# A recurrent attention layer and a ternary MLP on eight cores: the down projection of eleven of the sixteen chunk pairs as seven block products, in two parts

## The chip, the cores and the metric

The kernel runs on one Trainium2 chip, on all eight cores, each with one of the eight sequences of the batch; the cores exchange nothing. The metric is the device time in microseconds (us) of the slowest core. TensorE is called PE here, VectorE DVE, ScalarE ACT, GpSimd POOL and SyncE SP; SP issues nearly all transfers of the stages spoken of here.

## The reference, cut to what matters

```python
x = _layernorm(x + hla(x, W_q, W_k, W_v, W_o))            # recurrent attention, 4096 tokens x 1024
# the MLP, with INNER = 4096:
def _bitlinear(x, w):                                     # int8-like activations, ternary weights
    return einsum('bsi,oi->bso', _act_quant(x), _weight_quant(w))
gate = silu(_bitlinear(x, w_gate))
up = _bitlinear(x, w_up)
x = _layernorm(x + _bitlinear(gate * up, w_down))         # _act_quant scales each row by its maximum
```

`_act_quant` rounds a row to integers of at most 127 in size after scaling it by its own maximum, so `gate * up` of a row must be complete before the row can be rounded. `_weight_quant` gives each weight one of three values. Both fit exactly into small floating types, and so do small sums of them, which is what makes block products with sums of blocks exact.

## The kernel before, in words

A core first runs the attention for 32 chunks of 128 tokens, while it rounds the weights of the MLP (fp8; gate and up stay in SBUF as `wgs` and `wus`, down goes to `w8_hbm`). Then it runs the MLP for 16 pairs of chunks, n = 0 to 15; chunk k of a pair is 0 or 1. The time in question is that of the MLP.

For a pair n from 2 on, gate and up are computed in eight pieces p of 512 columns. The 2 by 2 by 2 blocks of a piece, eight block products in the plain way, are done as seven, `p1` to `p7`, each of four matmuls of 512 columns. In a piece p PE runs, in this order, p1, p5, p4 of piece p-1, p6, p2, p3 of piece p-1, p7: 28 matmuls. Their results sit in PSUM banks a, b, c, e of two sets. Around them, for each piece: ACT copies bank a to b after p1 (`copy_b`, L1497) and bank e to `ht` after p5 (`copy_q`, L1503); DVE adds into bank c after p6 (`add_c`, L1167), which p7 and p3 wait for; DVE adds after p7 (`add_d`, L1175), which p4 waits for; ACT takes silu of chunk 0 after p2 and of chunk 1 after p4 (L1470, L1489); DVE multiplies chunk 0 after p3 (`mul0`, L1152) and POOL chunk 1 (`mul1`, L588). `h_max` (L1187) takes the maximum of 1024 columns of `ht`, `h_scales` (L1196 to L1207) makes the scale of a chunk from four of them.

Then `down(n - 1, n)` (L928) multiplies the rounded `ht` of the pair before, transposed in `hqT`, by the down weights, which come from `w8_hbm` in eight pieces of 512 KB through four buffers `ring`: 128 matmuls in a row, with p4 and p3 of the last piece let in after the fourth and the eighth. Under these 128 matmuls everything else of the pair's end is done: the last `add_d`, `mul0` and `h_max`, the scales, the scaling by ACT (`h_scale`, L1510, eight of 1024 columns), the rounding by DVE (`h_round`, L1215, into four buffers `hq`), the transposition by DMA (`h_T`, L407), the sums of the next pair's input (`x_sums`, L1120 to L1128), and the ring loads. The results of `down` are added to the residual at the start of the next pair (`residual`, L1225, four times 512 columns), then `stats`, `normalise` and the store of y. `x_scales` (L1099 to L1108), `x_scale` and `x_round` (L1113) prepare the input of the next pair.

Each engine's list is written out by hand, and each engine runs its own in order: an instruction that waits for a semaphore holds up all behind it. SP's list, too: a transfer behind one that waits is not issued.

## Time and profile before

| what | us |
| --- | --- |
| median of 3 runs | 1955.18 (1953.63 to 1961.12) |
| the profiled execution, its own time | 1952.95 |
| span of its slowest core (core 4) | 1951.4 |
| spans of all eight cores | 1943.2 to 1951.4 |
| PE busy in the span | 1877.7 (96%) |
| DVE busy | 1211.8 (62%) |
| ACT busy | 946.1 (48%) |
| POOL busy | 378.9 (19%) |

The mean granted clock of PE is between 0.985 and 0.990 of full speed on every core. The durations of matmuls in the trace are those of one matmul from start to end (379 ns), while in a row one starts every 0.216 us; so PE's pace is read from starts, not from durations.

### The profile page before, as it was taken

To read this page: it belongs to the slowest core of one execution; us is meant where nothing else is said; L and a number is where in the kernel's file an instruction comes from. 1 tells how busy PE (TensorE), PEld (TensorE's weight loads), DVE (VectorE), ACT (ScalarE), POOL (GpSimd) and SP (SyncE) were. 2 spreads that over 40 slices of the span, in tenths; PEclk is the share of its full clock that TensorE was granted. 3 is DMA by queue.
4 is the path that set the end of the run, shared out by engine and by line. 5 is a ranking of instruction groups with operands and counts; after the bars stand their busy time and mean duration, and the time that the engine had idled before them with its cause. 6 is when DMAs were issued, how large, how long until landed. Compare 5 with 4: busy or idle time off the path is not lost.

```text
span 1951.4 us, 40446 instructions; the slowest of 8 cores (1943.2 to 1951.4 us)
## 1 busy us (share of the span) xinstructions
PE 1877.7 (96%) x14882; PEld 1026.5 (53%) x14882; DVE 1211.8 (62%) x1836; ACT 946.1 (48%) x1261; POOL 378.9 (19%) x476
## 2 busy tenths in 40 slices
PE   5899999999999889999999999999999999999997
PEld 5576777777676434444444444444444444444443
DVE  0465656878787759965655655655656556556553
ACT  1566676677677533343534444444435344434340
POOL 2011112332121174111110211211111102112110
PEclk9899999999999989999999999999999999999998
DMA  9989888788776533346356265364473562653636
GB/s 147 256 235 297 246 271 263 225 236 261 213 217 195 158 111 68 97 119 162 96 153 151 77 168 126 101 168 119 119 162 99 151 147 81 163 136 96 156 94 167
DMA packets 245857, 317.38 MB, mean 163 GB/s; under 512 B 176928, under 2 KB 185248, under 8 KB 241568
## 3 DMA queue, kind: packets, MB, share of 16 engines
q1 hardware_dynamic: 210720, 193.14, 37.5%
q0 software_dynamic: 34944, 121.65, 23.9%
q8 instruction: 123, 2.02, 0.4%
q14 instruction: 70, 0.57, 0.1%
HBM read 251.82 MB, written 37.75 MB: 148 GB/s over the span
## 4 chain that ended last, share of the span: by engine, by line
PE 91%; DMA 4%; DVE 2%; issue 2%; ACT 0%; SPq 0%; POOL 0%; DVEq 0%; POOLq 0%; ACTq 0%
PE pb L836 24%; PE pb L928 16%; PE pb L652 12%; PE pS L836 7%; PE pb L665 5%; PE pb L766 5%; PE pb L776 4%; PE pD L928 3%; PE pS L928 3%; PE pD L836 2%; PE pb L699 2%; PE pb L895 1%; DMA s1x<-s_hbm 1%; PE pb L742 1%; DMA wq_sb<-wq 1%
## 5 line engine op out<-in xcount | busy, mean ns | idle before, releaser
L928 PE MATMUL pb<-ring,hqT 128*128 128x512 fp8e4 x1408 | 390.9, 379 | 0.0
L588 POOL TENSOR_TENSOR ht<-ht,hq 128x512 f32<-128x512 f32 x112 | 141.9, 1267 | 477.3 <-ACT hq L1489 477.3
L836 PE MATMUL pb<-wgs,xA 128*128 128x512 fp8e4 x896 | 229.9, 379 | 0.0
L928 PEld LDWEIGHTS pb<-ring,hqT 128*128 128x128 f16 x1408 | 137.8, 98 | 166.9 <-issue 3.1
L1510 ACT ACTIVATE ht<-ht,cons,qm 128x1024 f32<-128x1024 f32 x128 | 148.6, 1230 | 96.1 <-DVE qm L1207 89.6
L1152 DVE TENSOR_TENSOR ht<-pb,ht 128x512 f32<-128x512 f32 x128 | 88.3, 691 | 140.9 <-ACT ht L1470 97.2
L836 PE MATMUL pb<-wus,xS 128*128 128x512 fp8e4 x672 | 172.5, 379 | 0.0
L1470 ACT ACTIVATE ht<-pb,cons,xsc 128x512 f32<-128x512 f32 x128 | 99.5, 777 | 140.4 <-PE pb L836 103.2
L1215 DVE TENSOR_SCALAR hq<-ht 128x1024 f16<-128x1024 f32 x128 | 87.6, 695 | 116.2 <-DMA hqT<-hq 85.1
L1187 DVE TENSOR_REDUCE amp<-ht 128x1 f32<-128x1024 f32 x128 | 154.9, 1210 | 2.1 <-issue 0.2
L652 PE MATMUL pb<-xTb,wq_sb 128*128 128x128 bf16 x2048 | 125.6, 225 | 23.5 <-DMA wq_sb<-wq 19.6
L836 PEld LDWEIGHTS pb<-wgs,xA 128*128 128x128 f16 x896 | 87.6, 98 | 105.7
L652 PEld LDWEIGHTS pb<-xTb,wq_sb 128*128 128x128 bf16 x2048 | 120.5, 101 | 26.7 <-issue 24.1
L652 PE MATMUL pb<-xTb,wk_sb 128*128 128x128 bf16 x2048 | 122.0, 221 | 6.4 <-issue 6.4
L652 PEld LDWEIGHTS pb<-xTb,wk_sb 128*128 128x128 bf16 x2048 | 116.2, 99 | 10.1 <-issue 7.1
L1077 DVE TENSOR_TENSOR x_c<-x_c,pb 128x512 f32<-128x512 f32 x64 | 43.4, 687 | 124.7 <-PE pb L766 124.7
L836 PE MATMUL pS<-wT,xA 128*128 128x512 fp8e4 x448 | 114.9, 379 | 2.2 <-DVE pb L1167 1.0
L665 PE MATMUL pb<-wv_sb,xTb 128*128 128x512 bf16 x512 | 116.9, 382 | 0.0
L836 PE MATMUL pb<-wT,xA 128*128 128x512 fp8e4 x448 | 114.9, 379 | 1.6 <-DVE pb L1167 0.4
L766 PE MATMUL pb<-wo_sb,oT 128*128 128x512 bf16 x512 | 115.7, 379 | 0.0
L1497 ACT COPY pb<-pb 128x512 f32<-128x512 f32 x56 | 31.9, 570 | 161.3 <-PE pb L836 161.3
L1497 ACT COPY pS<-pb 128x512 f32<-128x512 f32 x56 | 31.9, 570 | 159.1 <-PE pb L836 159.1
(180 smaller groups left out, 3137.8 us busy)
## 6 DMA issues: line engine op xcount, KB each, us to landing
ring<-w_hbm SPq DMA_DIRECT2D x128, 512.0 KB, 4.4
x_c<-x SPq DMA_DIRECT2D x32, 512.0 KB, 8.0
s_hbm<-x_c SPq DMA_DIRECT2D x32, 512.0 KB, 6.9
...
```

Source lines behind the costliest of these rows:

```text
L588: eng.tensor_tensor(hsl, hsl, gsc[p % 2], ALU.mult).then_inc(p_m1, 1)
L652: mm = eng.matmul(b[:, pp * 128:(pp + 1) * 128], w_sb[:, ic * D + p * 128:ic * D + (p + 1) * 128], xTb[c // 2 % 2][:, ic * 256 + xo:ic * 2 ...
L665: mm = eng.matmul(b[:], xTb[c // 2 % 2][:, ic * 256 + xo:ic * 256 + xo + 128], wv_sb[:, ic * D + r * 512:ic * D + r * 512 + 512], start=(i ...
L766: mm = eng.matmul(b[:], oT[:, p * 128:(p + 1) * 128], wo_sb[:, p * D + r * 512:p * D + r * 512 + 512], start=(p == 0), stop=(p == 7))
L776: mm = eng.matmul(bank[:], xa[:, ic * 128:(ic + 1) * 128], wsb[:, co:co + 512], start=(ic == 0), stop=(ic == 7))
L836: mm = eng.matmul(bank[:], xo[:, x0 + ic * 128:x0 + (ic + 1) * 128], wsb[:, w0 + ic * step:w0 + ic * step + 512], start=first and ic == 0, ...
L928: mm = eng.matmul(bk[r][:], hqT[k][:, kt * 128:(kt + 1) * 128], ring[l % 4][:, wo_:wo_ + 512], start=(kt == 0), stop=(kt == 31))
L1152: eng.tensor_tensor(hsl, up[:], hsl, ALU.mult).then_inc(v_m0, 1)
L1187: eng.reduce_max(amp[:, 4 * k + j:4 * k + j + 1], ht[k][:, j * 1024:(j + 1) * 1024], axis=AX.X, apply_absolute_value=True).then_inc(v_am, 1)
L1215: eng.tensor_scalar(hq[g % 4][:], ht[k][:, j * 1024:(j + 1) * 1024], -MAGIC, None, ALU.add).then_inc(v_q2, 1)
L1470: eng.activation(ht[0][:, p * 512:(p + 1) * 512], gate[:], AF.Silu, bias=CZERO, scale=xsc[:, 2 * (c % 4):2 * (c % 4) + 1]).then_inc(s_g0, 1)
L1510: eng.activation(hsl, hsl, AF.Identity, bias=CMAGIC, scale=qm[:, k:k + 1]).then_inc(s_q1, 1)
```

## The change

The down product of pairs m = 4 to 14 (`y_is_seven`) is done as seven block products too, and every down product is cut in two parts, one for each half of the 4096 inner columns. Part 0 stands behind piece 3 of the next pair's gate and up, part 1 behind piece 7 (pair 0 keeps both in one place, and the last pair has `down_last`). A part is seven products of eight matmuls (`y_product`), where a plain part has 64 matmuls (`down_part`). Between them stand p4 and p3 of the piece before, and p1 of the next piece; the seventh product comes behind p5 of the next piece. The weights of these products are `w8_hbm`, now in another layout, and `wt_hbm`, which holds sums of blocks that POOL makes in sixteen steps (`y_blocks`), three ahead of pair 2 and the rest between its products in pairs 2 to 4. The loads of the ring become fourteen for such a pair instead of eight. The sums of blocks of `hqT` are four f16 additions of 1024 columns on DVE in a part (`y_sums_1`, `y_sum_2`, `y_sum_4`). ACT copies one bank to another twice in a part (`copy_ya`, `copy_yc`), and DVE adds to the residual six times in a part (four times in a plain one).

The roundings of pieces j = 1 to 3 go to the gate and up of the next pair, behind `mul0` of its pieces 1 to 3, and `hq` has two buffers instead of four; `gsc` has one instead of two. `h_T` goes ahead of the stores of y in SP's list. The sets of banks follow `set_of(p)`. `h_max`, `x_scales` and `x_round` stand at other places.

```diff
+def y_is_seven(m):
+
+    return MW <= m < NP - 1
...
+def set_of(p):
+
+    return p % 2 if p < 4 else (p + 1) % 2
...
-        hq = [E2(nc.sbuf_tensor(f"hq{i}", [C, 1024], F16)) for i in range(4)]
+        hq = [E2(nc.sbuf_tensor(f"hq{i}", [C, 1024], F16)) for i in range(2)]
+        yS = E2(nc.sbuf_tensor("yS", [128, D], F16))
+        gsc = E2(nc.sbuf_tensor("gsc", [C, 512], F32))
...
+                for a in rest[1:]:
+                    ring_load(*a)
+                for k in (1, 0):
+                    h_T(n, k, 0)
+                ring_load(n, 0, 0)
+                for k in (1, 0):
+                    h_T(n, k, 1)
+                for i in range(1, 4):
+                    ring_load(n, 0, i)
...
                 if n + 2 < NP:
                     load(2 * n + 4)
...
+                for k in (1, 0):
+                    h_T(n, k, 2)
                 for k in range(2):
                     y_store(m, k)
+                for k in (1, 0):
+                    h_T(n, k, 3)
+                for k in range(2):
+                    r2_load(n, k)
+                if y_is_seven(n):
+                    for i in range(4, 7):
+                        ring_load(n, 0, i)
+                for i in range(4):
+                    ring_load(n, 1, i)
...
+            def down_part(m, part, n, p):
+
+                q = 8 * n + p - 1
+                bk = SETS[part]
+                y_free(q, False)
+                y_block(m, part, 0, bk, q, True, True, (lambda: p4(n, p),))
+                y_block(m, part, 1, bk, q, True, True, (lambda: p3(n, p),))
...
+                y_product(m, part, 0, bk["a"], hT(0, j), True)
+                p4(n, p)
+                e.wait_ge(v_yS, 4 * z + 1)
+                y_product(m, part, 1, bk["e"], yS, True)
+                p3(n, p)
+                e.wait_ge(s_ya, z + 1)
+                y_product(m, part, 2, bk["a"], hT(0, j + 1), False)
+                e.wait_ge(v_yS, 4 * z + 3)
+                y_product(m, part, 3, bk["b"], yS, False)
+                if p == 3:
+                    p1(n, 4)
+                elif n + 1 < NP:
+                    p1(n + 1, 0)
+                e.wait_ge(s_yc, z + 1)
+                y_product(m, part, 4, bk["b"], hT(1, j), False)
+                e.wait_ge(v_yS, 4 * z + 4)
+                y_product(m, part, 5, bk["c"], hT(0, j + 1), False)
+
+            def down_seven_end(m, part):
+                e.wait_ge(v_dn, DNFIRST[m, part] + 4 - part)
+                y_product(m, part, 6, SETS[part]["b"], hT(1, 2 * part + 1), False)
...
             def h_round(n, k, j):
                 g = place(n, k, j)
                 e.wait_ge(s_q1, g + 1)
-                if g >= 4:
-                    e.wait_ge(d_hT[(g - 4) % 8], 16 * ((g - 4) // 8 + 1))
...
+                if g >= 2:
+                    n2, k2, j2 = piece_at(g - 2)
+                    e.wait_ge(d_hT[2 * j2 + k2], 16 * (n2 + 1))
...
+                    if p not in (0, 4):
+                        mul0(n, p - 1)
+                    if p in (1, 2, 3):
+                        h_round(m, 1, p)
+                        h_round(m, 0, p)
+                    if p == 5:
+                        h_max(n, 1, 1)
+                    if p == 6 and n + 1 < NP:
+                        x_scales(2 * n + 3)
+                    if p == 7:
+                        if n + 1 < NP:
+                            x_round(2 * n + 3)
+                        h_max(n, 1, 2)
+                add_d(n, 7)
+                mul0(n, 7)
+                h_max(n, 0, 3)
+                if seven:
+                    y_sum_2(m, 1)
+                h_max(n, 1, 3)
+                h_scales(n, 1)
+                h_scales(n, 0)
...
+                if seven:
+                    copy_ya(m, 1)
+                silu1(n, 7)
+                h_scale(n, 1, 0)
+                if seven:
+                    copy_yc(m, 1, n)
```

DVE, from `add_c` of piece 7 to the scales of chunk 1, where the down product begins; before (L1167 is `add_c`, L1152 `mul0`, L1175 `add_d`, L1187 `h_max`, L1196 to L1207 `h_scales`):

```order
L1167 TENSOR_TENSOR pb<-pS,ht 128x512 [waits s_q,t_p6]
L1152 TENSOR_TENSOR ht<-pb,ht 128x512 [waits s_g0,t_u0]
L1175 TENSOR_TENSOR ht<-pS,ht 128x512 [waits t_p7]
L1187 TENSOR_REDUCE amp<-ht 128x1 [waits p_m1]
L1152 TENSOR_TENSOR ht<-pb,ht 128x512 [waits s_g0,t_u0]
L1187 TENSOR_REDUCE amp<-ht 128x1 [waits v_m0]
L1196 TENSOR_REDUCE hsc<-amp 128x1 [waits v_am]
```

The same stretch in the changed kernel (L1349 is `add_c`, L1332 `mul0`, L1289 `x_round`, L1369 `h_max`, L1357 `add_d`, L1468 `y_sum_2`, L1378 the first of `h_scales`):

```order
L1349 TENSOR_TENSOR pb<-pb,ht 128x512 [waits s_q,t_p6]
L1332 TENSOR_TENSOR ht<-pb,ht 128x512 [waits s_g0,t_u0]
L1289 TENSOR_SCALAR xq<-s1x 128x1024 [waits s_xq1]
L1369 TENSOR_REDUCE amp<-ht 128x1 [waits p_m1]
L1357 TENSOR_TENSOR ht<-pb,ht 128x512 [waits t_p7]
L1332 TENSOR_TENSOR ht<-pb,ht 128x512 [waits s_g0,t_u0]
L1369 TENSOR_REDUCE amp<-ht 128x1 [waits v_m0]
L1468 TENSOR_TENSOR yS<-yS,hqT 128x1024 [waits t_dr,v_yS]
L1369 TENSOR_REDUCE amp<-ht 128x1 [waits p_m1]
L1378 TENSOR_REDUCE hsc<-amp 128x1 [waits v_am]
```

`x_round` and an `h_max` now stand between `mul0` of piece 6 and `add_d` of piece 7, and `y_sum_2` behind `mul0` of piece 7 and an `h_max`.

DVE in the first pieces of a pair, from `add_c` of piece 1 to `add_d` of piece 2, before (L1242 is `normalise`, L1099 to L1108 `x_scales`):

```order
L1167 TENSOR_TENSOR pb<-pS,ht 128x512 [waits s_q,t_p6]
L1152 TENSOR_TENSOR ht<-pb,ht 128x512 [waits s_g0,t_u0]
L1175 TENSOR_TENSOR ht<-pS,ht 128x512 [waits t_p7]
L1242 TENSOR_SCALAR r2t<-r2t,bnmvb,rstd 128x1024 [waits p_rs]
L1099 TENSOR_REDUCE xsc<-s1x 128x1 [waits d_s1l]
```

The same place in the changed kernel (L1398 is `h_round`, L1492 `normalise`):

```order
L1349 TENSOR_TENSOR pb<-pS,ht 128x512 [waits s_q,t_p6]
L1332 TENSOR_TENSOR ht<-pb,ht 128x512 [waits s_g0,t_u0]
L1398 TENSOR_SCALAR hq<-ht 128x1024 [waits s_q1,d_hT1]
L1398 TENSOR_SCALAR hq<-ht 128x1024 [waits s_q1,d_hT0]
L1357 TENSOR_TENSOR ht<-pS,ht 128x512 [waits t_p7]
L1492 TENSOR_SCALAR r2t<-r2t,bnmvb,rstd 128x1024 [waits p_rs] x2
L1349 TENSOR_TENSOR pb<-pb,ht 128x512 [waits s_q,t_p6]
L1332 TENSOR_TENSOR ht<-pb,ht 128x512 [waits s_g0,t_u0]
L1398 TENSOR_SCALAR hq<-ht 128x1024 [waits s_q1,d_hT3]
L1398 TENSOR_SCALAR hq<-ht 128x1024 [waits s_q1,d_hT2]
L1357 TENSOR_TENSOR ht<-pb,ht 128x512 [waits t_p7]
```

Two roundings now stand between a `mul0` and the `add_d` behind it.

ACT at the end of a pair, before (L1489 is silu of chunk 1, L1470 of chunk 0, L1510 `h_scale`, L1497 `copy_b` of the next pair, L1503 `copy_q`):

```order
L1489 ACTIVATE hq<-pb,cons,xsc 128x512 [waits t_g1,p_m1]
L1470 ACTIVATE ht<-pb,cons,xsc 128x512 [waits t_g0]
L1489 ACTIVATE hq<-pS,cons,xsc 128x512 [waits t_g1,p_m1]
L1510 ACTIVATE ht<-ht,cons,qm 128x1024 [waits v_hs] x2
L1510 ACTIVATE ht<-ht,cons,qm 128x1024 x6
L1497 COPY pS<-pb 128x512 [waits t_p1]
L1503 COPY ht<-pD 128x512 [waits t_p5,v_q2]
```

ACT at the same end, with the down product's second part, in the changed kernel (L1808 is `copy_ya`, L1787 silu of chunk 1, L1821 `h_scale`, L1815 `copy_yc`, L1795 `copy_b` of the next pair):

```order
L1808 COPY pS<-pb 128x512 [waits t_dr]
L1787 ACTIVATE gsc<-pb,cons,xsc 128x512 [waits t_g1,p_m1]
L1821 ACTIVATE ht<-ht,cons,qm 128x1024 [waits v_hs]
L1815 COPY pb<-pS 128x512 [waits t_dr,v_m0]
L1795 COPY pb<-pb 128x512 [waits t_p1]
```

Before, the eight `h_scale` stood in a row here and no copy of a bank was among them; now `copy_yc` stands behind the first `h_scale`, which waits for `h_scales`.

## Rows read from the trace of the kernel before

**Rows 1.** Stretches of the MLP: us, busy of PE, PEld, DVE, ACT, POOL, clock, DMA share, GB/s
```profile
807.60:1908.60 1101.00, 1097.21 (x5057) 491.57 (x5056) 650.45 (x1084) 472.05 (x594) 163.56 (x168) 1.00 0.53 131
1908.60:1951.40 42.80, 29.71 (x130) 12.58 (x127) 14.77 (x24) 0.00 (x0) 3.51 (x8) 0.87 0.55 161
```

**Rows 2.** Timeline, piece 7 into the down product: start, us, engine line op [idle before]
```profile
1339.92 1.03 PE L836 MATMUL pb<-wus,xS 128*128 128x512 fp8e4 x4
...
1340.78 1.03 PE L836 MATMUL pS<-wT,xA 128*128 128x512 fp8e4 x4
1341.05 0.69 DVE L1152 TENSOR_TENSOR ht<-pb,ht 128x512 f32<-128x512 f32 x1 [1.03 <-ACT ht L1470]
...
1341.64 1.03 PE L928 MATMUL pb<-ring,hqT 128*128 128x512 fp8e4 x4
1341.91 0.69 DVE L1175 TENSOR_TENSOR ht<-pS,ht 128x512 f32<-128x512 f32 x1 [0.17 <-PE pS L836]
...
1342.75 1.02 PE L836 MATMUL pS<-wT,xA 128*128 128x512 fp8e4 x4
```

**Rows 3.** Timeline, the start of the next pair
```profile
1371.93 2.73 DVE L1225 SCALAR_TENSOR_TENSOR r2t<-pb,hsc,r2t 128x512 f32<-128x512 f32 x4 [5.16 <-PE pb L928]
...
1373.93 1.03 PE L836 MATMUL pb<-wgs,xA 128*128 128x512 fp8e4 x4
1374.57 0.69 DVE L1167 TENSOR_TENSOR pb<-pS,ht 128x512 f32<-128x512 f32 x1
...
1375.41 1.02 PE L836 MATMUL pS<-wT,xA 128*128 128x512 fp8e4 x4 [0.45 <-DVE pb L1167]
...
1376.74 0.67 DVE L1175 TENSOR_TENSOR ht<-pS,ht 128x512 f32<-128x512 f32 x1
```

**Rows 4.** Timeline, last maxima, scales and first scaling of a pair
```profile
1345.61 0.69 DVE L1152 TENSOR_TENSOR ht<-pb,ht 128x512 f32<-128x512 f32 x1 [1.88 <-PE pb L836]
1346.40 1.22 DVE L1187 TENSOR_REDUCE amp<-ht 128x1 f32<-128x1024 f32 x1
...
1347.73 0.16 DVE L1196 TENSOR_REDUCE hsc<-amp 128x1 f32<-128x4 f32 x1
...
1349.02 1.24 ACT L1510 ACTIVATE ht<-ht,cons,qm 128x1024 f32<-128x1024 f32 x1 [4.31 <-DVE qm L1207]
```

**Rows 5.** Groups by line, whole span: xcount, busy us, mean ns, idle before
```profile
L1215 DVE TENSOR_SCALAR hq<-ht 128x1024 f16<-128x1024 f32 x128 | 87.6, 695 | 116.2 <-DMA hqT<-hq 85.1 <-ACT ht L1510 30.1
...
L1497 ACT COPY pb<-pb 128x512 f32<-128x512 f32 x56 | 31.9, 570 | 161.3 <-PE pb L836 161.3
...
L1128 DVE TENSOR_TENSOR xS<-xA,xS 128x512 f16<-128x512 f16 x14 | 6.0, 425 | 1.5
```

**Rows 6.** Timeline, an x_scales from its first operation to the next add_c
```profile
1325.52 1.21 DVE L1099 TENSOR_REDUCE xsc<-s1x 128x1 f32<-128x1024 f32 x1
...
1327.31 0.69 DVE L1167 TENSOR_TENSOR pb<-pS,ht 128x512 f32<-128x512 f32 x1
```

**Rows 7.** SP's queue under the down product, then landing of L407 and DMA share of another
```profile
1435.00 5.04 SPq L407 DMA_TRANSPOSE hqT<-hq  x2
1440.14 1.68 SPq L392 DMA_DIRECT2D ring<-w_hbm  x2
1441.91 5.04 SPq L407 DMA_TRANSPOSE hqT<-hq  x2
...
DMA to landing us min/median/max: 3.7/5.6/6.6
...
1352.00:1378.00 26.00, 25.55 (x119) 11.32 (x118) 12.01 (x23) 9.99 (x11) 0.79 (x2) 1.00 0.99 214
```

**Rows 8.** Timeline, a POOL addition of fp8 and a DVE rounding beside it
```profile
737.43 2.00 POOL L567 TENSOR_TENSOR wT<-wgs,wT 128x1024 fp8e4<-128x1024 fp8e4 x1 [1.22 <-DVE wT L1135]
...
737.81 2.17 DVE L1113 TENSOR_SCALAR xq<-s1x 128x1024 f16<-128x1024 f32 x1
```

**Rows 9.** PE behind waits: timeline at the end, and that stretch's clock
```profile
1926.97 1.87 PE L895 MATMUL pb<-ring,hqT 128*128 128x512 fp8e4 x4 [2.57 <-DMA ring<-w_hbm]
...
1926.00:1932.00 6.00, 4.87 (x15) 1.71 (x16) 1.11 (x2) 0.00 (x0) 0.00 (x0) 0.72 0.60 233
```

More of the change, by code:

```diff
@@ L279, in build_program, with hT @@
         r2t = [E2(nc.sbuf_tensor(f"r2t{i}", [C, D], F32)) for i in range(2)]
-        gsc = [hq[i].ap().bitcast(F32) for i in range(2)]
+        def hT(k, j):
+            return hqT[k][:, j * 1024:(j + 1) * 1024]
         ones = p0lo.ap().bitcast(F32)[:, 0:128]
@@ L1390, in vector @@
+            if y_is_seven(NP - 2):
+                y_add_b(NP - 2, 1)
+            for j in range(1, 4):
+                for k in (1, 0):
+                    h_round(NP - 1, k, j)
             for k in range(2):
```

583 lines of the change are left out of this document (386 added, 197 removed).

## The prediction

> **What bounds the kernel now.** Read first the table by stretches. From the first down product to the last, 5056 matmuls (128 and 14 times 352) take 1101.0 us, PE is busy for 1097.2 of them, and its clock is full [rows 1]. Then the pace: in the timeline four matmuls start every 0.86 us, 0.216 each [rows 2], so 5056 need 1092.1 us. Only 8.9 us are lost in 14 pairs, 0.64 a pair. PE bounds the MLP, and every matmul taken out is worth 0.216 us as long as nobody makes PE wait. The second thing to see is how little room the other engines have at two places, although DVE is busy for only 59% of the stretch (650.5 of 1101.0, [rows 1]). In the timeline p3 of a piece ends 0.86 before its last product does; `mul0` starts at 1341.05, 0.27 after p3's end at 1340.78, and `add_d` at 1341.91, 0.27 after p7's end at 1341.64 [rows 2]. `add_d` takes 0.69, and PE needs about 0.15 more to start on it (`add_c` ends at 1375.26, PE starts at 1375.41 [rows 3]). Within the pieces p4 stands behind p1 and p5, 1.73 after p7's end. So `add_d` may start 0.89 after p7's end and does so at 0.27: it can be 0.62 late, and 0.17 of DVE's time is free between the two. What stands between `mul0` and `add_d` may take about 0.8 us; anything longer stops PE. In the kernel before nothing stands there.
>
> **The change part by part.** *Matmuls.* A seven-product pair needs 112 matmuls for the down product instead of 128. Eleven pairs save 176, at 0.216 that is 38.0 us. All else is a cost. I write D for the start of the down product, and use that a DVE operation behind another that has what it needs starts about 0.08 before that one ends (four additions of some 0.74 take 2.73, [rows 3]).
>
> *Work between mul0 and add_d.* `mul0` starts 0.59 before the piece's end [rows 2], and takes 0.61 to the next start. In pieces 1, 2 and 3 two roundings follow, 0.695 each [rows 5], 1.22 in a row: `add_d` starts 1.22 after the end, plus 0.69 and 0.15 is 2.06, against 1.73. PE waits 0.33, three times: 1.0. Behind piece 5 an `h_max`, 1.21 like the maximum in [rows 6], gives 1.99 against 1.73: 0.26. Behind piece 6 `x_scales`, 1.79 from its start to the next operation's [rows 6], gives 2.65: 0.92. Behind piece 7 `x_round` and an `h_max`, together 1.73, give 2.59 against 1.73 (p4 stands behind the first down product of eight matmuls): 0.86. At the pair's start `add_d` comes 2.17 behind `add_c` with `stats` between [rows 3]; the added `y_add_b` makes it about 3.0: 0.41. Sum 3.45.
>
> *y_sum_2 behind mul0 and h_max, second part.* Its product, the fourth, has only the third (1.73) between it and p3. The chain from p3's end: 0.27; `mul0` to an `h_max` that needs it, 0.79 (1345.61 to 1346.40, [rows 4]); `h_max` 1.13; `y_sum_2`; 0.15. The trace shows no f16 addition of 1024 columns. One of 512 takes 0.425 [rows 5], so it lies between that and twice that; I take 0.69, which is what the rounding of 1024 columns into f16 takes [rows 5]. Chain 3.03, wait 1.30 (1.03 to 1.46).
>
> *copy_yc behind h_scale, second part.* The fifth product may overwrite bank b once ACT has copied it, and ACT's list has `h_scale` ahead of the copy, which needs the scales, which need the last maximum. From the start of `y_sum_2`: 0.60, `h_max` and the step to the scales 1.32, from the first scale operation to `h_scale` 1.29 (1347.73 to 1349.02, [rows 4]), `h_scale` 1.15, copy 0.57 [rows 5], 0.15: 5.08. PE has the fourth product and p1 after a start that lies 0.84 behind that of `y_sum_2`, 3.43 in all: wait 1.65.
>
> *Small ones.* In pieces 0 and 4 p7 has only p2 between it and p6, while `add_c` needs 0.27 + 0.69 + 0.15: 0.26 each, 0.52 (the kernel before pays for this in piece 0 alone; it is in its 0.64, PE's wait of 0.45 there [rows 3]). `copy_yc` of the first part: 0.12. The other sums, the six additions of each part and both `copy_ya` fall into times in which PE has more than one product ahead, and cost nothing; if that cover goes they cost their own 0.6 to 0.7 each.
>
> Together 3.45 + 1.30 + 1.65 + 0.52 + 0.12 = 7.0 us of waits in a seven-product pair.
>
> *Transfers.* Two ring loads and two transpositions fill 6.91 us of a queue that is 99% busy (1435.00 to 1441.91, [rows 7]), so one of each is 3.45. A pair has six more ring loads. In themselves they fit, but SP's list puts three of them and a load of s1 ahead of the transpositions of j = 2, and the roundings of j = 3 now wait for these, with two buffers instead of four, ahead of `add_d` and so of p4. Those transpositions are issued at 0.8 and 2.2 into piece 3. With the median landing of 5.6 the second is there at 7.8, where the rounding would start at 7.0: 0.9 more wait (rounded up; with the shortest landing, 3.7, none). If the queue empties strictly in order, four transpositions and four loads from 0.8 into piece 2 are 13.8, 1.5 later than by that landing, and the fifth ring load of the first part comes about 1.0 late too: 3.4. I take 0.9, the median row, and keep 0 and 3.4.
>
> So a seven-product pair waits 7.0 + 0.9 - 0.64 = 7.3 us more than before. Eleven of them: 80.
>
> *Plain pairs.* Pairs 2 to 4 have the same lists with `down_part`, where p4 stands behind four matmuls (0.86) and not eight: the waits are 0.66 (two pieces), 2.06 - 0.86 = 1.2 at the first part, 2.59 - 0.86 = 1.73 at the second, 0.26, 0.92, 0.52 and 1.1 at the start (two additions there instead of one), 6.4 less 0.64: 5.7 each, 17 in all.
>
> *Beginning and end.* The rounding in pair 0 waits for a transposition behind seven loads: 0 to 6, I take 2. The last pair's eight roundings had a down product of 27.6 us over them and now have half, with transpositions through two buffers: 0 to 10, I take 5, next to the 2.6 us that PE waits for the ring there now [rows 9]. POOL's block sums, 64 additions of fp8 of 512 columns between the products of pairs 2 to 4: a rounding on DVE took 2.17 beside a POOL addition and not 0.70 [rows 5, 8]. Sixteen such meetings of up to 1.0 each, half of the 2.00 of POOL's 1024 columns, bound it at 16, with 0 below; most fall into DVE's free time, and I take 1. The Trainium skill, "SBUF — State Buffer" (section "SBUF: two separate sides"), says that DVE and GpSimd take their shared port pair as an exclusive lock for a whole instruction and that the loser blocks fully; rows 8 agree, with 2.17 for 0.70. By that rule every rounding or f16 addition that meets one of POOL's would wait its full rest, and this sum would be nearer to the 16 than to the 1. Together 8.
>
> Sum: -38 + 80 + 17 + 8 = +67 us on the profiled execution's own 1953 (its span is 1951.4, and 1.6 lie around it): 2020. The median of the runs shown is 2.2 above that execution, so I say 2022.
>
> **The rivals.** *Faster: the adds are not what PE waits for.* Place: p4 behind `add_d`, and the fourth and fifth products. If DVE's lists fall into time that PE leaves anyway, 38 us come off less the 8 and what little is left: 1920 to 1925. For it: DVE has over 40% idle. Against: the room is 0.8 us at a place [rows 2], and the lists put 1.2 to 1.8 there. It decides where a seven-product pair waits for less than 3.45 + 0.64 = 4.1 us, plain pairs aside.
>
> *Half the waits*: the maxima and scales are short enough, or the chain over `copy_yc` is broken by something I misread. The 80 becomes about 40: 1982.
>
> *Slower still: the queue.* Transpositions strictly in order, 3.4 and not 0.9 a pair: +28, 2050.
>
> *The clock.* After a wait of 2.57 four matmuls took 1.87 where 1.03 is the rule, and the stretch had 0.72 of the clock [rows 9]; a wait of 0.45 did nothing [rows 3]. If the waits of 1.3 and 1.65 cost as much as that one did, 0.84 each, it is 11 times 1.7, +19: 2041. For it: they lie between. Against: the stretch with 8.9 us of short waits has a clock of 1.00 [rows 1].
>
> *It does not do what it says*: products not fewer. The order of PE shows 112 for 128, so no chance is kept.
>
> **How the numbers follow.** The forecast (2000 to 2040) 0.48; queue or clock (2040 to 2080) 0.20; half the waits (1965 to 2000) 0.14; between that and no change (from 1945) 0.07, of which 0.04 within 0.5%; faster 0.11. Half a per cent, some 10 us, is what a measurement of this kernel can tell from no change. Slower by more than that: 0.48 + 0.20 + 0.14 + 0.03 = 0.85; within 0.04; faster 0.11. The range that leaves out at most 2 in 10 runs from 1962 to 2070.
>
> **What would show it.** In the changed profile: fewer matmuls by 176; PE waiting for the DVE line of `add_d` at p4, 0.3 to 0.9 at a time, most behind pieces 6 and 7; PE waiting 1.3 for the line of `y_sum_2` and 1.6 for ACT's `copy_yc` in every second part; DVE waiting for `hqT<-hq` ahead of `add_d` in piece 3; the pair's period near 80 us where it is 76.7 now (352 times 0.216 and 0.64). Wrong if `add_d` starts within 0.9 of p7's end everywhere, or if PE's waits from pair 5 on sum to less than 4.1 a pair.

## The result and the profile after

The changed kernel takes 2087.9 us (median of 4 runs, 2086.1 to 2103.6) where the kernel before takes 1958.2 beside it: a ratio of 1.0695, interval 1.0667 to 1.0722. It is slower, as forecast, by 130 us and not by 67, and lies outside the range of 1962 to 2070. From here on a time is the median without the executions that a lower granted clock on half of the chip made longer (in e5 0.91 to 0.95 instead of 0.98), while the expectations name medians of all (2101.5 in them is 2090.2 here, 2018.0 is 2016.8, 1960.8 is 1959.1).

The profile shows where. I cut each profiled execution at the rows in which POOL starts the normalisation of a pair's first chunk, which stand at the same place of every pair. Here are two of them in the kernel after (start, duration, engine, line, operation), the one of pair 5 and the one of pair 15:

```profile
1118.16 0.22 POOL L678 TENSOR_SCALAR rstd<-bnmvb 128x1 f32<-128x1 f32 x1 [18.93 <-DVE bnmvb L1487]
...
1966.39 0.22 POOL L678 TENSOR_SCALAR rstd<-bnmvb 128x1 f32<-128x1 f32 x1 [17.98 <-DVE bnmvb L1487]
```

Ten pairs lie between them, 848.2 us, 84.8 each (on the other cores of that execution 826.5 to 842.3). In the same way for the slowest core of each kernel that is spoken of below (us; the span is the sum):

| kernel | to pair 2 | pairs 2-4 | pairs 5-14 | pair 15 | its down product | span |
|---|---|---|---|---|---|---|
| before | 840.5 | 229.9 | 767.2 | 76.0 | 37.8 | 1951.4 |
| after | 839.4 | 278.7 | 848.2 | 94.6 | 41.0 | 2102.0 |
| e1, roundings ahead | 839.4 | 258.1 | 825.4 | 92.3 | 37.7 | 2053.0 |
| e5, four buffers | 846.8 | 261.5 | 851.1 | 84.4 | 44.9 | 2088.7 |
| e12, e5 and the transfers spread | 844.0 | 255.7 | 801.9 | 82.9 | 33.2 | 2017.7 |
| e14, spread, two buffers | 844.4 | 263.7 | 801.9 | 91.8 | 28.0 | 2029.8 |
| e9, spread and both lists mended | 838.6 | 249.1 | 757.0 | 80.2 | 32.6 | 1957.5 |
| e15, as e9, no seven products | 838.6 | 241.0 | 800.2 | 82.5 | 38.2 | 2000.5 |
| e16, e9 with the border mended | 845.0 | 241.5 | 754.4 | 78.4 | 32.7 | 1952.0 |

The profiled execution of the kernel after is the longest of its four, 150.6 us over the one of before: 48.8 in the three plain pairs, 81.0 in the ten pairs, 18.6 in pair 15, 3.2 behind it, and nothing in the beginning. Of the first column little can be read: it differs by up to 8 us (838.6 to 846.8) between kernels of the table.

The answer of after to [rows 1] is one row for the ten pairs and one for the end (window, length, busy of PE, PEld, DVE, ACT and POOL, clock, DMA share, GB/s):

```profile
1118.00:1966.00 848.00, 757.04 (x3359) 323.02 (x3359) 552.00 (x920) 350.10 (x460) 116.88 (x120) 0.98 0.57 156
...
2040.00:2102.00 62.00, 35.62 (x140) 14.64 (x138) 19.24 (x31) 3.25 (x3) 3.51 (x8) 0.80 0.58 153
```

PE has its 3360 matmuls instead of 3520, and stands still for 91 of 848 us where it stood still for 3 of 767. What it waits for in pairs 5 to 15 (total us, times, longest):

```profile
PE pS L941 <- DVE ht L1357: 36.2, 31, 5.0
PE pS L1065 <- ACT pb L1815: 17.7, 11, 2.3
PE pS L1065 <- DVE yS L1468: 14.0, 11, 1.3
PE pb L1065 <- DMA ring<-wt_hbm: 11.8, 9, 2.7
PE pb L941 <- DVE ht L1357: 11.4, 31, 0.7
```

L1357 is `add_d`, L1468 `y_sum_2`, L1815 `copy_yc`. The places that the forecast worked out are in the timeline of the end of a pair:

```profile
1608.41 1.89 PE L1065 MATMUL pb<-ring,hqT 128*128 128x512 fp8e4 x8
1610.15 0.68 DVE L1357 TENSOR_TENSOR ht<-pb,ht 128x512 f32<-128x512 f32 x1
1610.98 1.02 PE L941 MATMUL pb<-wT,xA 128*128 128x512 fp8e4 x4 [0.68 <-DVE ht L1357]
...
1614.43 1.89 PE L1065 MATMUL pb<-ring,hqT 128*128 128x512 fp8e4 x8
1616.63 0.68 DVE L1468 TENSOR_TENSOR yS<-yS,hqT 128x1024 f16<-128x1024 f16 x1
1617.56 1.89 PE L1065 MATMUL pS<-ring,yS 128*128 128x512 fp8e4 x8 [1.25 <-DVE yS L1468]
...
1619.84 1.24 ACT L1821 ACTIVATE ht<-ht,cons,qm 128x1024 f32<-128x1024 f32 x1 [6.91 <-DVE hsc L1378]
1620.98 0.58 ACT L1815 COPY pb<-pS 128x512 f32<-128x512 f32 x1
...
1621.84 1.89 PE L1065 MATMUL pS<-ring,hqT 128*128 128x512 fp8e4 x8 [1.53 <-ACT pb L1815]
```

An end of PE is modelled 0.16 too late, so the loss is read from starts. Eight matmuls from 1608.41 take 1.73, so PE could go on at 1610.14 and does at 1610.98: 0.84 for a forecast of 0.86. In the same way `y_sum_2` costs 1617.56 - 1616.16 = 1.40 (1.30 forecast) and `copy_yc`, which ACT starts behind its `h_scale`, 1621.84 - 1620.15 = 1.69 (1.65).

What the forecast did not have is in a plain pair, at the end of piece 3:

```profile
941.71 1.50 SPq L441 DMA_DIRECT2D ring<-w_hbm  x3
...
945.33 8.21 SPq L455 DMA_TRANSPOSE hqT<-hq  x2
...
956.60 1.72 DVE L1398 TENSOR_SCALAR hq<-ht 128x1024 f16<-128x1024 f32 x2 [4.69 <-DMA hqT<-hq]
...
958.24 0.67 DVE L1357 TENSOR_TENSOR ht<-pS,ht 128x512 f32<-128x512 f32 x1
...
959.06 1.86 PE L941 MATMUL pS<-wT,xA 128*128 128x512 fp8e4 x4 [6.22 <-DVE ht L1357]
```

Behind three ring loads two transpositions stand 8.2 us in SP's queue, the roundings wait 4.69 for their landing, `add_d` stands behind them, PE waits 6.22, and the four matmuls after it take 1.86 where 1.02 is the rule: PE had gone to its lower level of the clock, 1.2 GHz instead of 2.4. At the end PE waits 13.8 for a ring load behind four transpositions:

```profile
2050.05 11.58 SPq L455 DMA_TRANSPOSE hqT<-hq  x4
2061.72 0.53 SPq L441 DMA_DIRECT2D ring<-w_hbm  x1
...
2078.40 16.53 PE L1055 MATMUL pb<-ring,hqT 128*128 128x512 fp8e4 x64 [13.76 <-DMA ring<-w_hbm]
```

And in two stretches of one pair of the kernel after, the DMA share (last but one column) is 0.89 and then 0.01:

```profile
1563.00:1595.00 32.00, 28.44 (x124) 12.12 (x123) 17.85 (x26) 8.52 (x13) 3.80 (x3) 0.95 0.89 241
1596.00:1608.00 12.00, 11.19 (x53) 4.78 (x51) 7.78 (x14) 6.56 (x9) 2.54 (x2) 1.00 0.01 1
```

### The profile page after: what moved, and what is told of

Same layout as the page of the kernel before. It is cut to its first block, busy times and chain, and to the rows that moved or that the text cites. A ratio compares the mean times of both kernels' runs of the same rounds, so it can differ in the third digit from the quotient of the medians.

```text
span 2102.0 us, 41058 instructions; the slowest of 8 cores (2058.7 to 2102.0 us)
## 1 busy us (share of the span) xinstructions
PE 1877.8 (89%) x14642; PEld 1002.6 (48%) x14706; DVE 1335.1 (64%) x2024; ACT 964.6 (46%) x1305; POOL 485.1 (23%) x572
## 4 chain that ended last, share of the span: by engine, by line
PE 63%; DMA 13%; DVE 11%; issue 7%; SPq 3%; ACT 2%; DVEq 0%; POOL 0%; ACTq 0%; POOLq 0%
PE pb L941 13%; PE pb L757 10%; DMA hqT<-hq 6%; PE pb L770 5%; PE pS L941 5%; PE pb L871 5%; PE pb L1065 4%; PE pb L1012 4%; PE pb L881 4%; DMA ring<-wt_hbm 2%; SPq L455 2%; PE pS L1065 2%; DVE ht L1357 2%; DMA wk_sb<-wk 2%; DVE hq L1398 2%
## 5 line engine op out<-in xcount | busy, mean ns | idle before, releaser
L690 POOL TENSOR_TENSOR ht<-ht,gsc 128x512 f32<-128x512 f32 x112 | 142.1, 1268 | 628.9 <-ACT gsc L1787 628.6
L941 PE MATMUL pb<-wgs,xA 128*128 128x512 fp8e4 x896 | 229.9, 379 | 1.7 <-DVE r2t L1406 1.7
L1821 ACT ACTIVATE ht<-ht,cons,qm 128x1024 f32<-128x1024 f32 x128 | 157.2, 1236 | 122.1 <-DVE hsc L1378 100.4
L1332 DVE TENSOR_TENSOR ht<-pb,ht 128x512 f32<-128x512 f32 x128 | 88.3, 690 | 183.8 <-ACT ht L1770 86.6
L1065 PE MATMUL pb<-ring,hqT 128*128 128x512 fp8e4 x704 | 168.5, 385 | 13.1 <-DMA ring<-wt_hbm 11.8
L941 PE MATMUL pS<-wT,xA 128*128 128x512 fp8e4 x448 | 120.4, 393 | 61.3 <-DVE ht L1357 58.7
L1369 DVE TENSOR_REDUCE amp<-ht 128x1 f32<-128x1024 f32 x128 | 154.7, 1210 | 1.8
L757 PE MATMUL pb<-xTb,wq_sb 128*128 128x128 bf16 x2048 | 123.9, 223 | 18.8 <-DMA wq_sb<-wq 18.6
L1398 DVE TENSOR_SCALAR hq<-ht 128x1024 f16<-128x1024 f32 x128 | 92.1, 747 | 67.6 <-DMA hqT<-hq 56.2
L1012 PE MATMUL pb<-ring,hqT 128*128 128x512 fp8e4 x416 | 125.2, 400 | 5.5 <-DMA ring<-w_hbm 5.4
L757 PEld LDWEIGHTS pb<-xTb,wq_sb 128*128 128x128 bf16 x2048 | 118.8, 100 | 21.8 <-issue 19.0
L1065 PEld LDWEIGHTS pb<-ring,hqT 128*128 128x128 f16 x704 | 68.8, 99 | 102.4 <-issue 25.4
L770 PE MATMUL pb<-wv_sb,xTb 128*128 128x512 bf16 x480 | 109.8, 381 | 2.0 <-issue 0.4
L871 PE MATMUL pb<-wo_sb,oT 128*128 128x512 bf16 x480 | 109.0, 379 | 1.7
L1406 DVE SCALAR_TENSOR_TENSOR r2t<-pb,hsc,r2t 128x512 f32<-128x512 f32 x108 | 78.7, 746 | 45.9 <-DMA r2t<-s_hbm 24.4
```

Source lines behind the costliest of these rows:

```text
L690: eng.tensor_tensor(hsl, hsl, gsc[:], ALU.mult).then_inc(p_m1, 1)
L757: mm = eng.matmul(b[:, pp * 128:(pp + 1) * 128], w_sb[:, ic * D + p * 128:ic * D + (p + 1) * 128], xTb[c // 2 % 2][:, ic * 256 + xo:ic * 2 ...
L770: mm = eng.matmul(b[:], xTb[c // 2 % 2][:, ic * 256 + xo:ic * 256 + xo + 128], wv_sb[:, ic * D + r * 512:ic * D + r * 512 + 512], start=(i ...
L871: mm = eng.matmul(b[:], oT[:, p * 128:(p + 1) * 128], wo_sb[:, p * D + r * 512:p * D + r * 512 + 512], start=(p == 0), stop=(p == 7))
L941: mm = eng.matmul(bank[:], xo[:, x0 + ic * 128:x0 + (ic + 1) * 128], wsb[:, w0 + ic * step:w0 + ic * step + 512], start=first and ic == 0, ...
L1012: mm = eng.matmul(bk["abce"[2 * (i // 2) + k]][:], hT(k, j)[:, t * 128:(t + 1) * 128], w[:, t * 512:(t + 1) * 512], start=begin and i % 2 ...
```

## The experiments

Two theories at the start. L: the places in the lists of DVE and ACT make the waits. T: the transfers come late, from one queue that carries six more ring loads a pair, and DVE, which waits for them, passes this on. Each time stands beside one of the kernel before in the same group (1950.7 us for e1 to e4, 1953.0 for e5 to e10, 1951.6 for e11 and e12, 1954.2 for e13 to e15, 1953.7 for e16), and the ratio, with its 95% interval, is to that. The edits are given in short, as the order of the calls; they are not the lines of the diff.

**e1, roundings and scales ahead of add_c.**

```
-add_c(n, p); mul0(n, p - 1); h_round(m, 1, p); h_round(m, 0, p); add_d(n, p)
+h_round(m, 1, p); h_round(m, 0, p); add_c(n, p); mul0(n, p - 1); add_d(n, p)
 (x_round and the maxima in the same way; x_scales from piece 6 to 5, an h_max from 5 to 6)
```

> DVE's work between mul0 and add_d goes ahead of add_c: the roundings of pieces 1 to 3, the maxima and x_round of pieces 5 to 7, x_scales from piece 6 to 5. If the order of DVE's list is what PE waits for: the waits for the line of add_d (79.8 us on the slowest core, 82 times, and 0.16 more each that the row does not count: 93) nearly go, and with them the time that the clock is down behind the long ones: 1985 to 2005 us. If the transfers are the cause: the roundings wait for the same transpositions ahead of add_c instead, only the 0.3 to 0.9 of each order wait goes (14 pairs by 2.8): 2045 to 2060.

Measured 2054.1 us, ratio 1.0524 (1.0502 to 1.0546): 33 us saved, not the 85 to 100 of theory L. The waits for `add_d` are down to 2.5 us, and `add_c` has taken their place:

```profile
PE pS L941 <- DVE pb L1349: 25.0, 22, 3.5
PE pb L941 <- DVE pb L1349: 20.3, 11, 3.0
```

Whichever add stands behind a rounding waits, because the rounding itself waits for a transposition (33.8 us of DVE's time, 22 times, up to 4.4). That is for T; the 33 us that did come off are for L.

**e2, the chain of y_sum_2 and copy_yc ahead.**

```
-mul0(n, 7); h_max(n, 0, 3); y_sum_2(m, 1); h_max(n, 1, 3); ...; y_sum_4(m, 1)
+y_sum_2(m, 1); mul0(n, 7); h_max(n, 0, 3); y_sum_4(m, 1); h_max(n, 1, 3); ...
-h_scale(n, 1, 0); copy_yc(m, 1, n)
+copy_yc(m, 1, n); h_scale(n, 1, 0)
```

> In the second part of a seven-product pair y_sum_2 stands ahead of mul0, y_sum_4 behind the h_max after it, and ACT's copy_yc ahead of h_scale. If the two waits are what the lists make them (14.0 and 17.7 us in 11 pairs, 0.16 more each time: 35), they go: 2045 to 2058. If another wait takes their place (the ring of the second part, or the products' other sums): 2070 to 2085.

Measured 2076.9 us, 1.0634 (1.0599 to 1.0670). Both waits are gone, and two others are there, 15.0 us for the line of the additions of y and 17.4 for the ring (11.8 in the kernel after). Right mechanism, but 11 us of 32 came through.

**e3, the second transpositions ahead of three ring loads and the load of x.**

```
+h_T(n, 1, 2); h_T(n, 0, 2)
 ring_load(n, 0, 1..3); load(2 * n + 4)
-h_T(n, 1, 2); h_T(n, 0, 2)
```

> SP issues the transpositions of j = 2 ahead of three ring loads and the load of s1. If the queue's order is what makes the roundings of piece 3 late: the waits of 5 and 6 us at its add_d fall to 0.5, 30 to 50 us go with the clock: 2040 to 2055. If DVE's list is the main cause: 5 to 20 go: 2070 to 2083. If the ring loads come too late instead: slower than 2088.

Measured 2137.4 us, 1.0953 (1.0917 to 1.0989), 50 us worse. The long waits of roundings are gone, and what was put behind is late: the ring loads, and the load of s1, for which DVE's `x_scales` now waits (53.5 us in the ten pairs) with `y_sum_2` (L1469) behind it:

```profile
PE pb L1066 <- DVE yS L1469: 36.5, 10, 5.6
PE pb L1066 <- DMA ring<-wt_hbm: 32.9, 10, 6.2
```

So 50 us hang on where two entries stand among four others.

**e4, no block sums on POOL and none of their transfers** (its seven products read blocks of the plain weights, so y is another).

```
-y_blocks(g)                                    (all sixteen)
-src, g = ((w8_hbm, 0), (wt_hbm, 2), ...)[i]
+src, g = ((w8_hbm, 0), (w8_hbm, 2), ...)[i]
```

> POOL's block sums and their transfers are left out; the seven products load ring pieces of the same size from w8_hbm instead, so y is not the reference's. If the block sums make pairs 2 to 4 take 92 us instead of the 82 that the lists alone give: 30 us less, 2055 to 2062, and ACT no longer waits for POOL's mul1 (59.9 us in these pairs). If these pairs are slow by their lists and transpositions alone: 2080 to 2088.

Measured 2088.3 us, 1.0692 (1.0664 to 1.0719): the same as the kernel after. A single meeting does cost. This is DVE's pair of roundings beside POOL's addition in the kernel after, 2.18 where 1.28 is the rule:

```profile
944.57 2.18 DVE L1398 TENSOR_SCALAR hq<-ht 128x1024 f16<-128x1024 f32 x2
...
944.74 1.46 POOL L668 TENSOR_TENSOR yS<-yS 128x512 fp8e4<-128x512 fp8e4 x1
```

The Trainium skill, "SBUF — State Buffer" (section "SBUF: two separate sides"), has the loser of the shared pair blocked for the whole instruction; the rows agree, with 0.90 lost on DVE, whose second rounding ends 0.55 behind POOL's addition. The time of the kernel does not show it: 64 such additions left out change nothing, so that the forecast's 1 us was nearer than its bound of 16.

**e5, four buffers for the rounded h** (the two buffers of the rounded x serve as third and fourth, with their waits).

```
-in_=hq[place(n, k, j) % 2][:]
+in_=(hq[1 - k] if j % 2 else xq[1 - k])[:]
```

> The kernel after, its rounded values of h in four buffers again instead of two: the third and fourth are the two buffers of the rounded x, which stand empty while h is rounded. The order of every engine and of SP's queue is left alone. Theory B (with two buffers a rounding waits until the transposition of the last but one has landed, and the adds behind it wait too): TensorE's waits for the second add (line 1357 of the kernel after) fall from 47.6 to about 30 us in pairs 5 to 15 and from 31.9 to about 12 in the three plain pairs, the end gets some 7 us shorter, together 2035 to 2055 us. Theory Q (SP's queue is full, and the landing of the transpositions and loads sets the time whatever the buffers): 2075 to 2090 us.

Measured 2090.2 us, 1.0722 (1.0684 to 1.0760): nothing gained. The waits for `add_d` (now L1365) did fall as theory B said, to 22.4 us in pairs 5 to 14 and to 15.7 in the plain pairs, and the plain pairs and the end (the last two columns of the table) got 17 and 6 us shorter. But in the ten pairs with seven products the waits for the ring took all of it, from 11.2 to 37.9:

```profile
PE pb L1071 <- DMA ring<-wt_hbm: 37.9, 10, 4.6
PE pS L1071 <- ACT pb L1835: 15.4, 10, 1.8
PE pS L1071 <- DVE yS L1488: 12.6, 10, 1.3
PE pb L947 <- DVE ht L1365: 11.3, 30, 0.7
PE pS L947 <- DVE ht L1365: 11.1, 30, 1.1
```

The transpositions are issued earlier, and the loads behind them come later. In these pairs theory B falls as a cause of the time; Q stands.

**e6, the cut in two parts alone**: `y_is_seven` returns False, no block sums.

> The kernel after with the cut in two parts alone: no pair takes seven block products, and GpSimd makes no block sums; all pairs go as pairs 2 to 4 do in the kernel after. It has 176 matmuls more (38.0 us at 0.216 us). If the plain pairs are slow of themselves (the three measured 90.3 us each against 83.6 of a pair with seven products), it takes about 2087 + 11 x 6.7 = 2160 us (2140 to 2180). If the three plain pairs are slow only by where they stand, behind the beginning, it is 38 us of matmuls less some 35 us of waits of the seven products, about 2090 us (2080 to 2105).

Measured 2123.4 us, 1.0875 (1.0852 to 1.0898), between the two. The ten pairs take 87.7 each against 84.8 with seven products and 76.7 before. So the cut in two parts costs 11 us a pair in this order of lists and transfers, and the seven products win back 3.

**e7, four buffers and DVE's work in both gaps of a piece.**

```
+h_round(m, 1, p)                          (p 1 to 3)
 h_max(n, 0, 1)
+h_max(n, 1, 1)                            (p 5)
 y_sums_1(m, 1)
+x_scales(2 * n + 3)                       (p 6)
 h_max(n, 0, 2)
+h_max(n, 1, 2)                            (p 7)
 add_c(n, p); mul0(n, p - 1)
 h_round(m, 0, p)                          (p 1 to 3, as before)
 x_round(2 * n + 3)                        (p 7, as before)
 add_d(n, p)
```

> Four buffers as in the run before it, and VectorE's work spread over both gaps of a piece: of the two roundings of pieces 1 to 3 one ahead of the first add and one behind it; both maxima of pieces 5 and 7, and the scales of x behind the block sums of piece 6, ahead of the first add; the rounding of x alone behind it. Theory L (the places in VectorE's list make the waits for the adds, once no rounding waits for a transposition): the waits for both adds fall to under 1 us a pair with seven products, 2005 to 2030 us. If the loads and transpositions set the time: 2040 us or more, with the waits for the ring grown.

Measured 2041.4 us, 1.0460 (1.0428 to 1.0492). The waits for both adds fell to 4.8 us in the ten pairs, as L had it, and 35.7 us of waits for the ring stayed, as T had it. Both are at work.

**e8, all three at once**: e7, the edits of e2 with the adds of e and d between the two scales, stores and r2 loads ahead of the last transpositions, and at the end ring loads first.

> The run before it, and three more edits: the block sums of the second part, the adds of y and the fourth copy ahead of the scales of h (the second block sum ahead of the last product by up, the fourth ahead of the last maximum, the adds of e and d between the two scales); on SP's queue the stores of y and the loads of r2 ahead of the last transpositions and of the later ring loads, and the load of x ahead of three ring loads; at the end the ring loads of the last pair ahead of its transpositions. Theory: waits under 3.4 us a pair, which is what the 16 matmuls fewer give a pair; 1945 to 1985 us, the kernel before 1951 to 1958. If new waits take the place of those removed, as in the second run: 1990 to 2020 us.

Measured 2035.0 us, 1.0437 (1.0405 to 1.0469). That is 6 us under e7, with intervals that overlap, and above both ranges: a clear miss. `y_sum_2` and `copy_yc` are gone from the waits, the ring has 39.1 us, and the plain pairs lost 21 us again. What pointed to the cause is the DMA share of two stretches in a row:

```profile
1592.00:1624.00 32.00, 28.59 (x124) 12.11 (x122) 21.21 (x33) 13.49 (x18) 5.86 (x6) 0.91 0.90 232
1626.00:1648.00 22.00, 21.84 (x102) 9.72 (x101) 14.85 (x21) 9.75 (x14) 2.53 (x2) 1.00 0.23 81
```

The first 32 us are full, and the 22 us after them are busy for less than a quarter. The orders tried so far (e3, e8) moved entries within the full stretch.

**e9, the transfers spread over the pair.**

```
 x_T, the rest of part 1's ring loads
+ring_load(n, 0, 0); load(2 * n + 4); ring_load(n, 0, 1); ring_load(n, 0, 2)
 h_T(n, k, 0)
+ring_load(n, 0, 3)
 h_T(n, k, 1); y_store(m, k); h_T(n, k, 2); r2_load(n, k)
 ring_load(n, 0, 4..6); ring_load(n, 1, 0)
+h_T(n, k, 3); load(2 * n + 5)
 ring_load(n, 1, 1..3)
```

and POOL issues the load of its next block one piece ahead of the sums, which puts the last block into pair 5; one add of y stands behind the next `add_c`, and PE waits for the last ring pieces at their first use.

> The eighth run with its transfers spread: in that run the DMA engines stand at 97 to 99% of busy in the first pieces of a pair and nearly empty from piece 5 to the pair's end. Three ring loads of the first part and the load of x go ahead of the first transpositions, the last transpositions of a pair behind the ring loads of the first part, GpSimd loads its next block a piece ahead of its use, one add of y goes behind the first add of the next pair, and at the end TensorE waits for each ring piece at its first use. Theory: the waits for the ring come of transfers that are bunched, so they fall from 39 to under 12 us in the pairs with seven products (79.5 to about 76.5 us a pair, 30 us in all), the plain pairs fall from 89 to 83 us each, the end by 8 us: 1975 to 1995 us. If the bytes of the ring bound it whatever the order, 2030 us or more.

Measured 1959.1 us, 1.0037 (1.0014 to 1.0061): 76 us less than e8, more than I expected, with the same bytes. No wait for the ring is left in pairs 5 to 14; they take 75.7 us each, one less than before: 81.9 for pair 5, and 75.0 for each of the other nine.

**e10, half of each ring load's bytes** (y is another).

```
+w = 4096 if l < 4 else 2048
-eng.dma_start(out=ring[l % 4][:], in_=src[:, g * 4096:(g + 1) * 4096])
+eng.dma_start(out=ring[l % 4][:, 0:w], in_=src[:, g * 4096:g * 4096 + w])
```

> The kernel after, but from the fifth ring load on each loads half of its 512 KB, so y is not the reference's; every instruction, wait and order stays. If the late transpositions and ring loads come of the bytes that share the DMA engines, the waits for the second add fall to what VectorE's list makes of them (3.5 us a pair with seven products, under 8 us a plain pair), those for the ring and the end's to near nothing: 2040 to 2060 us. If they come of the order of one queue in which each entry waits for its turn, it stays within 10 us of the kernel after, 2078 to 2090 us.

Measured 2043.3 us, 1.0459 (1.0434 to 1.0485): 45 us less than the kernel after, where only the order of the queue would have left it as it was. The ring loads land in 2.9 to 3.2 us instead of 5.0 to 5.2. So the bytes in flight at that density are a cause. They are not all of it: the expectation had the waits for the ring near nothing, and they stayed (11.4 us in the ten pairs, 11.2 in the kernel after), while those for `add_d` fell from 47.5 to 24.6. The same bytes moved apart gave more than halving them (e14 below, 60 us).

**e11, the border of two pairs**: in e9, `h_round(m, 0, 0)` and half of the statistics behind the `add_d` of the next pair's first piece, and the last products of a plain piece behind 8 matmuls instead of 4.

> The ninth run with VectorE's work at the pair's border moved on: the rounding of the first piece of the other chunk and the second half of that chunk's statistics behind the second add of the next pair's first piece; in the parts without block sums the last products of a piece stand behind 8 matmuls instead of 4, so that the second add has 1.73 us; in the last pair the rounding ahead of one add of y. Waits at the border of 1.2 us a pair with seven products, and of 1.6 and 1.07 us in a plain pair, should fall to about 0.3: 1940 to 1952 us, which is 0.3 to 0.9% under the kernel before. Rival: what is moved makes another add late by as much, 1957 to 1965 us.

Measured 2022.8 us, 1.0358 (1.0334 to 1.0382): 64 us worse than e9, beyond both sides. ACT's rows show why:

```profile
1586.13 0.78 ACT L1823 ACTIVATE ht<-pb,cons,xsc 128x512 f32<-128x512 f32 x1 [5.35 <-DVE xq L1439]
1586.81 1.23 ACT L1874 ACTIVATE ht<-ht,cons,qm 128x1024 f32<-128x1024 f32 x1
1587.94 0.58 ACT L1848 COPY pS<-pb 128x512 f32<-128x512 f32 x1
```

ACT's silu of the new pair (L1823) writes where the moved rounding (L1439) still reads. It waits 5.35 us, the copy behind it (L1848) is late, and PE waits 3.7 for that in every pair. I had followed what waits for the rounding on SP, and not on ACT.

**e12, the transfers spread alone**: e5 with e9's order of SP and POOL and its waits of PE at the end, no edit of DVE's or ACT's lists.

> The kernel after with four buffers (the fifth run, 2101.5 us) and the new order of SP's queue, GpSimd's blocks a piece ahead and the ring's waits at the end at their first use, without any edit of VectorE's or ScalarE's order. What it saves against the fifth run is what the bunched transfers cost by themselves: the ring's 37.9 us in pairs 5 to 15 and the end's, 2045 to 2065 us, with the waits for the second add, the block sum and the fourth copy (about 5.5 us a pair) left as they are. If the order of the transfers only helped because VectorE's list was changed too, it stays above 2080 us.

Measured 2016.8 us, 1.0330 (1.0304 to 1.0356): 73 us less than e5, 49 of them in the ten pairs, where, but for POOL's last block in pair 5, only the order of SP's transfers is another. The expectation (2045 to 2065) had counted the ring's waits alone; the longer time of PE at the lower clock went with them. What is left in pairs 5 to 14 is the waits of the lists, and the clock is full:

```profile
PE pS L1087 <- ACT pb L1851: 15.4, 10, 1.8
PE pS L1087 <- DVE yS L1504: 12.6, 10, 1.3
PE pS L961 <- DVE ht L1381: 12.5, 30, 1.5
PE pb L961 <- DVE ht L1381: 12.3, 30, 0.9
...
1100.00:1900.00 800.00, 742.55 (x3353) 319.54 (x3354) 550.59 (x918) 348.70 (x459) 122.78 (x124) 1.00 0.62 164
```

**e13, e9 with the rounding directly behind the next add_c**, and one half of the statistics behind `add_d`, the other half in piece 1.

> The ninth run (1960.8 us) with two things only moved at the pair's border, since in the eleventh the late rounding kept ScalarE's silu of the next pair waiting, which writes where the rounding reads, and with it the copy that TensorE waits for (3.7 us in each pair): the rounding of the other chunk's first piece right behind the first add of the next pair (not behind the second), and one half of the statistics behind the second add; the last products of a plain piece behind 8 matmuls. If that cause is right, the wait for the copy is gone and the border's 1.2 us of waits fall to about 0.5: 1942 to 1956 us. Rival: the copy still waits (ScalarE's silu comes too late even so), 1965 us or more.

Measured 1955.9 us, 1.0012 (0.9992 to 1.0032), the upper edge of what was expected. The copy's wait is gone, so the cause named for e11 holds.

**e14, the kernel after with the transfers spread, two buffers.**

> The twelfth run (2018.0 us: new order of the transfers, four buffers) with two buffers again, so the kernel after with the order of the transfers alone. If two buffers cost nothing of themselves and the four of the fifth run gave nothing because of them, 2015 to 2030 us. If a rounding has to wait for the transposition of the last but one once the ring's loads no longer hide it, 2035 to 2055 us, with DVE's roundings ended by the landing of hqT.

Measured 2027.5 us, 1.0373 (1.0354 to 1.0392): 60 us less than the kernel after, by the spread transfers, with the buffers and the lists of DVE and ACT left as they were. The ten pairs take 801.9 us as with four buffers. Two buffers cost 8 us in the plain pairs of the slowest core (1 to 9 over the cores) and 4 in the last two columns, and nothing elsewhere.

**e15, e9 without seven products and blocks.**

> The ninth run with no pair in seven products and without GpSimd's blocks: what the cut in two parts costs by itself when the lists and the transfers are in order. It has 176 matmuls (38.0 us) more than the ninth run. A plain pair of the ninth run took 83 us with the blocks' traffic beside it, a pair with seven products 75.4. If the 83 are the two parts' own, 11 x 7.6 more: about 2044 us (2030 to 2055). If they come of the blocks and of the beginning, a plain pair later costs what it did before the change, 76.7 us: about 1975 us (1962 to 1985).

Measured 2003.6 us, 1.0262 (1.0243 to 1.0280), between the two. A plain pair takes 80.0 us in pairs 5 to 14 and 80.3 in pairs 2 to 4. So with everything else in order the cut in two parts costs 3.3 us a pair (80.0 against 76.7), and the seven products win back 4.3 (80.0 to 75.7; 5.0 in all but pair 5). The blocks and their traffic cost the first three pairs of e9 8 us (249.1 against 241.0); with e13's and e16's lists that is gone (241.5 with the blocks).

**e16, e13 with both adds of y ahead of the rounding**, and in the last pair the scales and roundings ahead.

> The thirteenth run with the two last adds of y of a pair ahead of the rounding behind the first add of the next pair, and in the last pair both scales of h ahead of the adds of y, with the roundings ahead of one of them. The 0.89 us that TensorE waits for the add of y at the border (9.8 us in pairs 5 to 15, 2.6 in the plain ones) should fall to the 0.28 us of the ninth run, and the wait of 4.2 us for the first transpositions at the end to about 2: 1956.1 - 6.8 - 1.5 - 2 = 1946 us (1942 to 1951), at or under the kernel before. Rival: the rounding 1.3 us later keeps ScalarE's silu and the copy waiting, as in the eleventh run: 1960 us or more.

Measured 1953.1 us, 0.9997 (0.9986 to 1.0007), above the 1942 to 1951 that I expected. It equals the kernel before; no version here beats it. By the table it gains 12.8 us in the ten pairs and 2.7 at the end, and gives 11.6 back in the three plain pairs and 4.5 in the beginning of this execution.

One cost in it is not of the seven products. Pair 5 takes 82.8 us and the other nine 74.6 each on average (81.9 and 75.0 in e9). In its piece 3 a row of DVE and one of PE show a wait:

```profile
1103.87 0.69 DVE L1502 TENSOR_TENSOR yS<-hqT 128x1024 f16<-128x1024 f16 x1 [5.77 <-DMA wt_hbm<-yS]
...
1106.52 1.86 PE L961 MATMUL pS<-wT,xA 128*128 128x512 fp8e4 x4 [4.04 <-DVE pb L1378]
```

The first `y_sums_1` waits for all sixteen blocks, and since e9 POOL makes the last of them in pair 5. PE waits 4.04 us for it and then runs at its lower clock. No run took this away, so what it would be worth is open.

## Why the prediction was half right

*PE bounds the kernel, and a matmul is worth 0.216 us*: right. e12 and e9 have 336 matmuls a pair, and e9 gets 75.7 us for 72.6 of work.

*The waits that the lists make, 7.0 us a pair*: right, and e12 and e14 are the proof. Without bunched transfers a pair took 80.2 us with four buffers and with two. The forecast without its term for transfers is 6.4 more waits (7.0 less 0.64) and 3.5 us of matmuls fewer than 76.7, which is 79.6. Single terms: 0.86 behind piece 7 was 0.84, `y_sum_2` 1.30 was 1.40, `copy_yc` 1.65 was 1.69, `x_scales` behind piece 6 0.92 was 0.89 (0.73 in its row, and the modelled 0.16). That PE's waits must sum to over 4.1 us a pair was met with 8.3 (the five rows above over eleven pairs).

*Transfers, 0.9 us a pair (0 to 3.4)*: this step failed. After and e12 differ by 46.3 us in ten pairs, 4.6 a pair: more than the upper end, of which 13 us are PE's longer busy time at the lower clock (757.0 against 742.6, less 1.3 for 6 matmuls) and 33 waits. That is the slowest core; over the eight it is 2.5 to 4.6 a pair, above 3.4 on four of them. I took the median landing of the old order, 5.6 us, and asked only whether one rounding would miss it. The end that I kept as a rival, a queue that empties in order, had its price right for the slowest core's waits (3.4, against 3.3 measured), and had the rounding and the ring late, as they were; it had nothing for the clock, and it was not taken. The sign was in [rows 7]: a share of 0.99 under the down product of before. What was missing is to lay all transfers of the changed pair over its time. That there is room for them e14 shows: the same bytes in another order, and 60 us less.

*Plain pairs, 5.7 us each*: failed, 16.3 in the profiled execution (10.6 to 16.3 over its cores). In e12, with the transfers spread, 8.6 are left, 2.9 more than the lists' 5.7, and no run says of what; in e15, with lists and transfers in order and no blocks, 3.7. The rest, up to 7.7, is the transfers, and the largest single waits are 6.4 and 6.2 us in piece 3, a term which the sum had for seven-product pairs (at 0.9) and left out for these.

*Beginning 2, end 5, POOL 1*: the beginning is 0 (839.4 against 840.5) as far as that column tells, and POOL 0 (e4). The end failed: pair 15 and its down product take 21.8 us more, where the terms give 8.9 (3.9 for a seven-product pair and 5). e14 and e12 split it: 135.6 us in the kernel after become 119.8 with the transfers in another order and the ring awaited piece by piece, and 116.1 with four buffers as well, so the two buffers, which I had named, were 4 and the queue 16.

*The clock*: as a rival it had the wrong waits. In e12 the waits of 1.3 and up to 1.8 us left the ten pairs at 1.00, and the eight matmuls behind each took their usual 1.89. In the kernel after, four matmuls behind the wait of 6.22 took 1.86, and 16 behind one of 2.58 for the ring took 5.19 where 3.61 is the rule; 16 behind another of 2.68 took 3.61. So waits of this length went either way, and together they are the 13 us above. The clock came with the transfers.

The forecast was 66 us short. The profiled stretches give 42 to the ten pairs (81.0 against 38.5), 32 to the plain pairs (48.8 against 17), 13 to the end (21.8 against 8.9) and -4 to the beginning and POOL, 83 in all; the profiled execution lies 16 us above the median of its runs.
